# The clip of the experts' linear side on VectorE: one tensor and two constants, or two tensors with a spread column of limits

**Profile.** The page is one execution under the profiler, slowest core; times in us unless marked ns, Lnnn a source line. Parts: engine busy times, 40 slices in busy tenths (PEclk is TensorE's granted clock), DMA queues, the critical chain, the costliest instruction groups (busy, mean ns, idle before and its releaser), DMA issues.

```text
span 356.1 us, 6688 instructions
## 1 busy us (share of the span) xinstructions
PE 318.6 (89%) x1948; PEld 236.0 (66%) x1948; DVE 291.2 (82%) x580; ACT 226.7 (64%) x420; POOL 183.3 (51%) x241
## 2 busy tenths in 40 slices
PE   1769898999999999999599998969999999999963
PEld 1747576777777776767377775746777777767731
DVE  6689687888888888887642899998999989998981
ACT  4634878787878788767794658554455645564531
POOL 2177257474717355588000054724776676756770
PEclk9958999999999999999986999989999999999995
DMA  6810000000000000000000051202121311222200
GB/s 187 301 48 2 5 4 3 3 3 4 4 3 3 2 2 2 2 5 2 5 0 2 6 118 61 59 29 62 53 66 60 89 59 59 82 65 70 83 24 29
DMA packets 8216, 14.82 MB, mean 42 GB/s; under 512 B 2024, under 2 KB 2544, under 8 KB 8064
## 3 DMA queue, kind: packets, MB, share of 16 engines
q1 hardware_dynamic: 8032, 14.25, 13.3%
q10 hardware_dynamic: 160, 0.28, 0.3%
HBM read 13.15 MB, written 1.11 MB: 40 GB/s over the span
## 4 chain that ended last, share of the span: by engine, by line
PE 71%; DVE 13%; issue 6%; ACT 5%; DMA 1%; POOLq 1%; POOL 0%; DVEq 0%; ACTq 0%
PE bank L1124 11%; PE bank L1126 11%; PE bank L1125 11%; PE bank L1218 9%; PE bank L1190 8%; PE bank L1204 7%; PE bank L1394 7%; DVE M L831 3%; PE bank L1248 2%; DVE F L1096 2%; DVE F L1041 1%; PE bank L1233 1%; DMA xs<-in_x 1%; PE bank L1389 1%; DVE F L1050 1%
## 5 line engine op out<-in xcount | busy, mean ns | idle before, releaser
L831 DVE TENSOR_REDUCE M<-bank 128x2 f32<-128x512 f32 x128 | 85.7, 683 | 15.5 <-PE bank L1190 15.0
L487 POOL TENSOR_TENSOR F<-F 128x512 f32<-128x512 f32 x35 | 45.6, 1304 | 87.6 <-DVE F L1096 87.6
L565 ACT ACTIVATE F<-bank 128x512 f32<-128x512 f32 x128 | 73.6, 600 | 11.9 <-PE bank L1204 10.5
L1124 PE MATMUL bank<-Kx,w13h 128*128 (+1 forms) x144 | 69.5, 483 | 0.0
L1190 PE MATMUL bank<-Kx,Qst 128*128 128x512 f32 x128 | 59.3, 466 | 5.3 <-DVE M L831 5.2
L692 ACT ACTIVATE F<-bank,b 128x512 f32<-128x512 f32 x36 | 24.8, 689 | 52.5 <-PE bank L1126 52.4
L1204 PE MATMUL bank<-Qst,Kx 128*128 128x256 f32 x256 | 52.9, 292 | 4.9 <-ACT F L565 4.4
L1126 PE MATMUL bank<-Kx,w13h 128*128 (+1 forms) x144 | 56.8, 394 | 0.0
L1125 PE MATMUL bank<-Kx,w13l 128*128 (+1 forms) x144 | 56.5, 393 | 0.0
L1204 PEld LDWEIGHTS bank<-Qst,Kx 128*128 128x128 f32 x256 | 47.9, 195 | 10.7 <-ACT F L565 5.2
L478 POOL TENSOR_TENSOR F<-F,cwB 128x512 f32<-128x512 f32 x32 | 46.6, 1457 | 0.5 <-ACT F L729 0.5
(11 more groups left out here) (149 smaller groups left out, 586.1 us busy)
## 6 DMA issues: line engine op xcount, KB each, us to landing
cwB<-cw_scratch SPq DMA_DIRECT2D x32, 256.0 KB, 3.3
F<-in_w SPq DMA_DIRECT2D x1, 2304.0 KB, 9.6
Qst<-mhl SPq DMA_DIRECT2D x64, 4.0 KB
out_y<-ga_b SPq DMA_DIRECT2D x4, 256.0 KB
xs<-in_x SPq DMA_DIRECT2D x3, 256.0 KB, 4.0
w<-in_w SPq DMA_DIRECT2D x1, 576.0 KB, 10.5
xs<-in_x ACTq DMA_DIRECT2D x1, 256.0 KB, 4.2
w<-in_w SPq DMA_DIRECT2D x1, 256.0 KB, 4.3
```

What stands on the lines that cost most here:

```text
L487: pool.tensor_tensor(av[r], X[r], sg[r], ALU.mult).then_inc(a_ready, 1)
L565: act.activation(pt[i % PE_RING], bank[ST_BANK + i % 2][:], ACT.Exp, scale=SCALE)\
L831: dve.tensor_reduce(out=M[:, par, i % 2, 2 * (i // 2):2 * (i // 2) + 2], in_=bank[S_BANK + i % 2][:].rearrange("p (a k) -> p a k", a=2), a ...
L1124: pe.matmul(out, hi, rhi, start=True, stop=False)
```

**Starting point.**

| what | value |
|---|---|
| median time of three runs | 359.13 us |
| time of the profiled execution, and its span | 357.9 us, 356.1 us |
| busy over the span: PE, DVE, ACT, POOL | 318.6, 291.2, 226.7, 183.3 us |
| busy from 295 to 315 us (of 20.00 us): PE, DVE, POOL | 20.00, 19.62, 14.71 us |
| L1394 in one expert and the next, start of its pair on the chain | 301.09, 304.72 us |
| L1041 of the first and of the last of the 27 experts in the last three chunks, start | 243.70, 341.92 us |
| L1053, the clip that changes: count, shortest, median, longest | 36, 427 ns, 959 ns, 1046 ns |

**Task.**

```python
def swiglu(h):
    g = jnp.minimum(h[..., ::2], LIMIT)                    # LIMIT = 7.0
    l = jnp.clip(h[..., 1::2], -LIMIT, LIMIT)
    return g * jax.nn.sigmoid(ALPHA * g) * (l + 1.0)

h1 = jnp.einsum('td,efd->etf', xt, w1) + b1[:, None, :]
h3 = jnp.einsum('td,efd->etf', xt, w3) + b3[:, None, :]
a = swiglu(h1 * h3)
y = jnp.einsum('etf,edf->etd', a, w2) + b2[:, None, :]
```

**Change tried.** The clip to plus or minus 7 was a tensor-scalar instruction with two constants. It becomes a scalar-tensor-tensor instruction: the maximum with the constant -7, then the minimum with a second tensor operand, a column of 128 sevens read again for each of the 512 tokens. GpSimd fills the column once at the start of the kernel, and DVE waits for it once ahead of the first chunk.

```diff
+        lim = sb("lim", [P, 1])
...
+        lim_set = sem("lim_set")
...
             pool.memset(zcol[:], 0.0)
+            pool.memset(lim[:], LIMIT).then_inc(lim_set, 1)
...
                     dve.wait_ge(pl_ready, k + 1)
-                    dve.tensor_scalar(pl[r], pl[r], -LIMIT, LIMIT, ALU.max, ALU.min).then_inc(lc_ready, 1)
+                    dve.scalar_tensor_tensor(out=pl[r], in0=pl[r], scalar=-LIMIT, in1=lim[:].to_broadcast([P, CW]),
+                                             op0=ALU.max, op1=ALU.min).then_inc(lc_ready, 1)
...
             dve.wait_ge(w13lo, NX)
+            dve.wait_ge(lim_set, 1)
             dve.wait_ge(pv_mm, G * NB)
```

**Effect.** Run time went up by 1.7%.

The changed kernel takes 362.85 us at the median of four executions (362.41 to 367.28), beside 358.84 us for the kernel before (356.38 to 359.35 in four). The ratio over the runs is 1.0174, 95% interval 1.0114 to 1.0234: slower, and inside the range that was forecast. In a second set of executions it took 362.73 us beside 357.62 us, ratio 1.0167 (1.0073 to 1.0261).

A forecast was written before the change was run, and what follows sets the result against it. It took the DVE-GpSimd loop, almost level with TensorE, as the bound; +5.3 us in the last three chunks, about +1.1 in the first and 0.2 for the last clip made +6.6, so 365.7 us, range 361.5 to 369.

The forecast's parts named there:

- the last three chunks: Experts from 243.70 to 341.92 us: 26 turns, now 98.2 us, forecast to take 103.5 us, so +5.3 us.
- the first chunk: DVE has no gap there for six clips, less one slack of 0.25 us: forecast about +1.1 us.
- the time to which the sum was added: Whole kernel: the sum of +6.6 us was put on the time before the change, giving 365.7 us.
- a loop between DVE and GpSimd: Last three chunks: join, sigmoid's multiply, routing multiply, next join; 3.68 us a turn beside TensorE's 3.63, forecast 3.94.
- The clip and GpSimd still exclude each other: Linear clip on DVE: the new form, like the old, ends just behind GpSimd's sigmoid multiply, so only streaming time counts.
- The rival: Linear clip: 0.68 us instead of 0.96 beside GpSimd, TensorE alone bounds, 358.4 us; only overall chance given, 0.07 faster.
- 0.26 us a clip: Linear clip on DVE: streaming two tensors takes 0.68 us against 0.43, ahead of the routing multiply and next gated product.
- each finishing add: Last three chunks: three such adds of 0.6 us put on the 26 turns' 102.4 us.
- The end: After the last chunk's turns: the last clip adds 0.2 us.
- The sum: Last three chunks, first chunk and last clip together: +6.6 us.

**Why the prediction was right, and which of its sizes were off.**

The forecast was 365.7 us, range 361.5 to 369, slower with 0.85; measured were 362.85 us and, in a second set, 362.73 us. The direction and the mechanism hold; three sizes were off: the last three chunks, the first chunk, and the time to which the sum was added.

- **The main cause.** With its second tensor, a spread column, in SBUF, the clip does not run beside GpSimd's multiplies on tensors in SBUF: it waits for GpSimd's multiply to end, then streams some 0.26 us longer than the old form, and GpSimd's next multiply waits for it in turn. That stretches a loop between DVE and GpSimd that already took as long as TensorE's work. It is shown by one run: with the same two-tensor clip on the same 512 columns but the column in PSUM, the clip fell from 1227 to 687 ns, GpSimd's routing multiply from 1.73 to 1.29 us, one expert from 3.95 to 3.63 us (TensorE's own time), and the kernel took 355.31 us against 358.43 us for the kernel before, where the changed kernel took 362.85 us. With the column in SBUF but half as many elements, one expert's clip was as long as the old one (0.97 us) and the time 357.04 us against 358.43, no difference by the interval.
- **The clip and GpSimd still exclude each other: right.** It was read off a 32-element two-tensor compare of the routing with a spread operand that took 1.04 us beside GpSimd. The rival, that a spread column needs no port that GpSimd uses, fell: the clip's record ends 0.54 to 0.56 us behind GpSimd's multiply in all 33 turns in which the two meet. The Trainium skill, "SBUF — State Buffer", section "Who interferes with whom", states the exclusion for two SBUF inputs; this trace agrees (1.23 us beside GpSimd, 0.69 us alone).
- **0.26 us a clip: right.** Where GpSimd is still the clip went from 427 to 691 ns; one turn of the loop, from one expert's join to the next, went from 3.68 to 3.95 us, forecast 3.94. The Trainium skill, "VectorE: DVE Perf Modes", section "The perf-mode tier table", ranks 32-bit tensor-scalar instructions in SBUF at twice the rate of tensor-tensor ones; the traces agree for this clip, as its two-tensor form took 425 ns at the shortest on 256 columns and the one-tensor form 427 ns on 512.
- **The last three chunks: mis-sized, 5.3 us forecast, 4.62 and 4.81 measured in two traces.** The step that failed counted each finishing add (VectorE's one add for each chunk's output) at its full 0.6 us. After the change one such add (L1106) lies in front of the gated product (L1044) and pushes the gated clip (L1047) behind the end of GpSimd's multiply (L481), so that the gated clip runs in 0.43 instead of 0.73 us; the timeline of the kernel after shows it:

```profile
294.86 0.74 DVE L1044 SCALAR_TENSOR_TENSOR F<-bank,b,F 128x512 f32<-128x512 f32 x1
...
295.64 0.73 DVE L1047 TENSOR_SCALAR F<-F 128x512 f32<-128x512 f32 x1
...
298.29 1.74 POOL L481 TENSOR_TENSOR F<-F,cwB 128x512 f32<-128x512 f32 x1
...
298.81 0.68 DVE L1106 TENSOR_TENSOR ga_b<-bank,xs 128x512 f32<-128x512 f32 x1
299.41 0.73 DVE L1044 SCALAR_TENSOR_TENSOR F<-bank,b,F 128x512 f32<-128x512 f32 x1
300.18 0.43 DVE L1047 TENSOR_SCALAR F<-F 128x512 f32<-128x512 f32 x1
...
303.05 0.74 DVE L1044 SCALAR_TENSOR_TENSOR F<-bank,b,F 128x512 f32<-128x512 f32 x1
```

  Two turns with the add take 303.05 - 294.86 = 8.19 us, not 2 x 3.95 + 0.6 = 8.50; three times 0.31 us is 0.9 us, against 0.5 to 0.7 us missing; the small rest, in the other direction, was not followed. (The forecast's own terms add up to 103.6 us and not to its 103.5.)
- **The first chunk: mis-sized the other way, 1.1 us forecast, 1.93 and 1.49 measured in two traces.** The forecast's own terms, six clips of 0.26 us less 0.25 us, make 1.3 us. Up to VectorE's split that feeds the routing, behind five clips, the delay was 0.82 us (that split starts 25.37 us after the first product, 24.55 before the change). Then TensorE's clock stood at 0.58 (0.57 in a second trace of the changed kernel) for four microseconds that had the full clock before, VectorE's next linear product came later, and the clip behind it found GpSimd already in its next multiply and waited it out (1.16 and 1.72 us against 0.50). This one turn grew from 6.34 to 7.15 and 7.17 us, where the sum had 0.26 us for a clip; a part of it came back before the chunk's end.
- **The end: right**, 0.2 us forecast, 0.25 measured.
- **The sum against the time.** The stages add up to 6.80 and 6.55 us, forecast 6.6. That these agree so well is partly luck, as the last three chunks were put too high and the first too low. The median rose by 4.0 and 5.1 us only. The step that failed added the stages to 359.13 us and so took the part ahead of the experts as fixed: it varies from execution to execution (its end lay between 198.15 and 201.98 us in seven traces). In the two profiled executions it was 1.86 us shorter after the change (198.27 against 200.13 us), and 6.80 less 1.86 gives the 5 us by which their spans differ (361.1 and 356.1 us). The 359.13 us was also a high draw of three; later sets of the same kernel gave medians of 358.43 and 357.62 us.

**What to carry to other kernels.**

Before a one-tensor DVE instruction is made a two-tensor one, ask where the second tensor lies and what GpSimd does meanwhile: here the same instruction cost 0.54 us less with its column in PSUM, although it worked on as many elements. A record that ends just behind another engine's instruction, turn after turn, is waiting for it; only the piece behind that end can be saved or added, and here it counted in full (0.26 us a clip, 0.27 us a turn), as both engines stand in one loop. And compare stages between fixed points of the trace when the part ahead of the change varies by more than the effect.

**What the runs showed of the hardware that was not expected.**

- A clip that is slower by itself (687 against 427 ns) but has one operand in PSUM beats the old one: with the limit column in PSUM the kernel took 355.31 us against 358.43 (ratio 0.9932, 0.9881 to 0.9984). Of this 1.52 us lie between the first expert's product and the last add, where neither engine waits for the other any more; the rest lies ahead of the experts, where the clip does not run. The one-tensor form of before was paying for the exclusion too, 0.96 instead of 0.43 us.
- Clip and GpSimd took turns in the order in which their records start. In the usual turn, in the last chunk, the clip's record starts at 341.52 us and that of GpSimd's next multiply at 342.15; the clip goes first (it ends at 342.75 us, the multiply at 343.88). In one turn of the first chunk the multiply started first, in both traces of the changed kernel; in the second of them by 0.13 us (229.16 against 229.29 us): the multiply took its bare 1.29 us, and the clip waited for its end and took 1.72 us.
- TensorE's granted clock fell to 0.58 and 0.57 at a place of the first chunk only where the slower clip delayed the work ahead of it (two traces, against 1.00 in five); in the first of them, with 0.82 us of delay ahead of it, DVE's next linear product then waited 0.87 us more. Why the clock fell was not tried.
